# A state space layer for four batches: a loop with cleared semaphores rewritten as straight code

### Which function is being tuned?

```python
def _layernorm(x, axis=-1, eps=1e-05): ...

def _L0_attn_ref(hidden_states, in_proj_w, conv_w, conv_b, A_log, dt_bias, D, norm_w, out_proj_w):
    # HIDDEN 256, INTER 512, HEADS 32 of 16, STATE 128, CONV_K 4; hidden_states (4, 512, 256)
    proj = hidden_states @ in_proj_w.T
    gate, hBC, dt = split(proj, [INTER, INTER + CONV_DIM])
    hBC = silu(causal depthwise conv of hBC over the sequence + conv_b)
    xs, B, C = split(hBC, [INTER, INTER + STATE])
    A = -exp(A_log)
    dt = clip(softplus(dt + dt_bias), 0, 100)
    xdt, Ad = xs * dt, A * dt                     # then cut into chunks
    L = exp(_segment_sum(Ad))                     # decay between two positions of a chunk
    G = einsum("bclhn,bcshn->bclsh", C, B)
    Y_diag = einsum("bclsh,bcshp->bclhp", G * L, xdt)
    states = einsum("bclhn,bclhp->bchpn", B * decay_states, xdt)   # carried from chunk to chunk
    Y_off = einsum("bclhn,bchpn->bclhp", C, carried states) * exp(A_cum)
    y = (Y_diag + Y_off + D * xs) * silu(gate)
    y = y * rsqrt(mean(y * y) + EPS) * norm_w
    return y @ out_proj_w.T

x = hidden_states
x = x + _layernorm(_L0_attn_ref(_layernorm(x), ...))    # the layer that the diff touches
x = x + _layernorm(_L0_ffn_ref(_layernorm(x), ...))     # attention and 32 experts, 4 per token
```

### Which lines change?

The three stages become one block: the four batches are written out one behind the other, and every semaphore counts on through all of them, so nothing is cleared and no barrier is left. ORDER changes: convolutions and their taps now lie among the segment sums, the transposed rows (xnT) of the batch after next and the rows of x (xT) stand at the end of a batch, ahead of or beside the output product. The normalised rows xn are made at the end of the batch before by VectorE, those of batch 0 by ScalarE. x is loaded once, straight into the tile x1 that takes the result. The norm of the output works on PSUM with the root folded in, and its result is added to x1 within the next batch's segment sums. The copies of B and C go, two buffers in turn take their place; the decay sums use bf16 masks with the step split in three parts; GpSimd clears xbd in place of VectorE.

```diff
-        x_sb = sb("x_sb", [P, NT, HID])
...
-        ORDER = [("dec", 0)] + [("seg", i) for i in range(6)] + [("xnT0", 0), ("xnT1", 0), ("seg", 6), ("dt", 0)]
-        ORDER += [("seg", 7), ("seg", 8), ("conv", 4), ("seg", 9), ("seg", 10), ("conv", 5)]
-        ORDER += [("seg", 11), ("seg", 12), ("conv", 0), ("seg", 13), ("st", 0), ("seg", 14), ("st", 1), ("seg", 15)]
-        ORDER += [("st", c) for c in range(2, NCH - 1)] + [("dT", 0), ("off", 0), ("dT", 1), ("diag", 0), ("off", 1)]
-        ORDER += [("conv", 1), ("dT", 2), ("diag", 1), ("bT", 0), ("off", 2), ("dT", 3), ("diag", 2), ("conv", 2)]
-        ORDER += [("g", 0), ("off", 3), ("x0", 0), ("x0", 1), ("diag", 3), ("conv", 3), ("gate", 0), ("gate", 1)]
-        ORDER += [("yT", c) for c in range(INTER // P)] + [("gate", 2), ("gate", 3)]
-        ORDER += [("out", 0), ("out", 1)] + [("xT", t) for t in range(NT)]
...
+        reader = {"xnT": (xnT_ok, NK, 1), "dt": (z_ok, 1, 1), "conv": (tap, NC, TAPS - 1), "gate": (sg_ok, NT, 1),
...
+        ORDER = [("dec", 0), ("seg", 0), ("seg", 1), ("seg", 2), ("conv", 4), ("seg", 3), ("seg", 4), ("conv", 5)]
+        ORDER += [("seg", 5), ("seg", 6), ("dt", 0), ("seg", 7), ("conv", 0), ("seg", 8), ("seg", 9), ("conv", 1)]
+        ORDER += [("seg", 10), ("seg", 11), ("seg", 12), ("conv", 2), ("seg", 13), ("seg", 14), ("seg", 15), ("conv", 3)]
+        ORDER += [("st", 0), ("st", 1), ("dT", 0), ("st", 2), ("st", 3), ("off", 0), ("diag", 0), ("dT", 1), ("st", 4)]
+        ORDER += [("off", 1), ("st", 5), ("gate", 0), ("diag", 1), ("st", 6), ("off", 2), ("dT", 2), ("gate", 1)]
+        ORDER += [("off", 3), ("diag", 2), ("bT", 0), ("dT", 3), ("g", 0), ("diag", 3), ("gate", 2), ("gate", 3)]
+        ORDER += [("x0", 0), ("x0", 1), ("xnT", 0), ("xnT", 1)] + [("yT", c) for c in range(INTER // P)]
+        ORDER += [("xT", t) for t in range(NT)] + [("out", 0), ("out", 1)]
...
+        def free_no(name, b, i=0):
+
+            each, m = reader[name][1:]
+            return m * (b * each + (CONV_ORDER.index(i) if name == "conv" else i) + 1)
...
+                step(pool.memset(xbd[:], 0.0))
+                for b in range(BATCH):
+                    if b == LAST:
+                        att.gpsimd_first(pool)
+                    pool.wait_ge(xtok_ok, NT * (b + 1))
+                    pool.wait_ge(ad_ok, b + 1)
+                    if b:
+                        full(pool, "dT", b - 1, NT - 1)
...
+                    pool.wait_ge(dsuf_ok, b + 1)
+                    if b:
+                        full(pool, "out", b - 1, 1)
...
+                def load_x(b0, b1, ready):
+                    sp.dma_start(x1[:, b0 * NT * HID:b1 * NT * HID].rearrange("p (t h) -> p t h", h=HID),
+                                 x[b0 * SEQ:b1 * SEQ, :].rearrange("(t p) h -> p t h", p=P)).then_inc(ready, 16)
...
+                load_x(1, 2, x_in1)
+                sp.dma_start(w_out[:], woutT.rearrange("(k p) n -> p k n", p=P)).then_inc(w_out_ok, 16)
+                load_x(2, BATCH, x_rest)
+                front_done(sp)
+                sp.wait_ge(adp_ok, BATCH)
+                att.sync_early(sp)
...
+                    elif name == "dec":
+                        for q, mask in enumerate((tri[:], suf[:], half[:, 0, :], half[:, 1, :])):
+                            for part in range(3):
+                                m = te.matmul(to[:, q * P:(q + 1) * P], mask, adq[:, part, :, :].rearrange("p t h -> p (t h)"),
+                                              start=part == 0, stop=part == 2)
...
-                        elif name == "dec":
-                            rhs = ad[:].rearrange("p t h -> p (t h)")
-                            te.matmul(to[:, 0:P], tri[:], rhs, start=True, stop=True)
-                            te.matmul(to[:, P:2 * P], suf[:], rhs, start=True, stop=True)
-                            for q in range(2):
...
+                def shift(b):
+                    act.wait_ge(b_shift, 2 * (b + 1))
+                    for t in range(NT):
+                        act.activation(x_tile(b, t), x_tile(b, t), ACT.Identity, bias=b_off[:, t:t + 1]).then_inc(moved, 1)
...
+                rstd(0)
+                act.wait_ge(f_shift, 1)
+                for t in range(NT):
+                    act.activation(xn[:, t, :], x_tile(0, t), ACT.Identity, bias=f_off[:, t:t + 1],
+                                   scale=f_rstd[:, t:t + 1]).then_inc(xn_ok, 1)
...
-                        act.activation(b_cur[:], btok[:], ACT.Copy).then_inc(handed, 1)
-                        act.activation(c_cur[:], xc[:, 5, :], ACT.Copy).then_inc(handed, 1)
...
+                def normed(b):
+                    dve.wait_ge(f_rstd_ok, b + 1)
+                    full(dve, "xnT", b - 1, NK - 1)
+                    for t in range(NT):
+                        dve.tensor_scalar(xn[:, t, :], x_tile(b, t), f_mv[:, t, 0:1], f_rstd[:, t:t + 1],
+                                          ALU.subtract, ALU.mult).then_inc(xn_ok, 1)
...
+                def out_stats(b):
+                    for t in range(NT):
+                        full(dve, "out", b, t // 2)
+                        dve.bn_stats(b_st6[:, t, :], product(b, t)).then_inc(b_stat, 1)
...
+                def out_scale(b):
+                    dve.wait_ge(b_rstd_ok, b + 1)
+                    dve.tensor_tensor(b_scale[:], b_rs[:], b_rstd[:], ALU.mult).then_inc(b_shift, 1)
+                    dve.wait_ge(b_shift, 2 * b + 1)
+                    dve.scalar_tensor_tensor(out=b_off[:], in0=b_mv[:, :, 0], scalar=-1.0, in1=b_scale[:], op0=ALU.mult,
+                                             op1=ALU.mult).then_inc(b_shift, 1)
+
+                def out_sum(b):
+                    for t in range(NT):
+                        dve.wait_ge(moved, NT * b + t + 1)
+                        dve.scalar_tensor_tensor(out=x_tile(b, t), in0=product(b, t), scalar=b_scale[:, t:t + 1],
...
+                for b in range(BATCH):
+                    F, N = b < LAST, b + 2 < BATCH
+                    f = b + 1
+                    if b:
+                        out_stats(b - 1)
+                    suffix(b)
+                    mt_part(b, 0, 1)
+                    if b:
+                        out_scale(b - 1)
+                    mt_part(b, 1, 3)
+                    if b:
+                        out_sum(b - 1)
...
+                        taps(f, 4)
+                    else:
...
+                    mt_part(b, 3, 5)
+                    if F:
+                        taps(f, 5)
+                    if N:
+                        stats(b + 2)
+                    mt_part(b, 5, 7)
+                    if F:
+                        step_sum(f)
+                    else:
...
+                    mt_part(b, 7, 8)
...
+                        step_one(f)
+                        taps(f, 0)
+                    mt_part(b, 8, 10)
...
+                        taps(f, 1)
+                    mt_part(b, 10, 13)
...
+                        taps(f, 2)
+                    mt_part(b, 13, 16)
...
+                        taps(f, 3)
+                    else:
...
+                    for c in range(3):
+                        state(b, c)
+                    across(b, 0)
+                    state(b, 3)
+                    state(b, 4)
+                    gated(b, 0)
+                    across(b, 1)
+                    state(b, 5)
+                    gated(b, 1)
+                    state(b, 6)
+                    across(b, 2)
+                    gated(b, 2)
+                    across(b, 3)
+                    gated(b, 3)
...
+                        within_chunk(f)
+                    else:
+                        for k in range(NK):
+                            att.vector_xT0(dve, k, where("x0", b, k))
+                        att.vector_low(dve)
+                    if N:
+                        normed(b + 2)
...
+                        step_rest(f)
+                        step_size(f)
+                        decay_parts(f)
...
-            if not last:
-                clear(nc, s)
-
-        stage(None, 0, setup=True)
-        with nc.Fori(0, BATCH - 1) as b:
-            stage(b, b + 1)
-        stage(BATCH - 1, None, last=True)
```

More of the change, by code:

```diff
@@ new lines, in mamba_phase @@
+        ORDER += [("xT", t) for t in range(NT)] + [("out", 0), ("out", 1)]
+        work = [(n, 0, i) for n, i in SETUP] + [("xnT", 1, k) for k in range(NK)]
+        for b in range(BATCH):
+            for n, i in ORDER:
+                if n == "x0":
+                    work += [(n, b, i)] if b == LAST else []
+                elif n == "xnT":
+                    work += [(n, b + 2, i)] if b + 2 < BATCH else []
+                elif n in FRONT:
+                    work += [(n, b + 1, i)] if b < LAST else []
+                else:
+                    work.append((n, b, i))
@@ new lines, in mamba_phase, with freed, where, fill @@
+        at = {w: k for k, w in enumerate(work)}
+        def free_no(name, b, i=0):
```

(285 more changed lines are left out.)

968 lines of the change are left out of this document (458 added, 510 removed).

### What does the profiler show before the change?

One profiled execution on the slowest core, in us unless ns is written; L12 is line 12 of the kernel. 1 busy time (PEld: TensorE's weight loads), 2 busy tenths in 40 slices (PEclk: granted clock), 3 DMA queues, 4 the chain that ended last, 5 costly groups with the idle time before them and its releaser, 6 DMA issues.

```text
span 1243.6 us, 21854 instructions
## 1 busy us (share of the span) xinstructions
PE 1091.7 (88%) x7137; PEld 845.3 (68%) x7137; DVE 867.0 (70%) x2008; ACT 687.1 (55%) x1733; POOL 414.2 (33%) x469
## 2 busy tenths in 40 slices
PE   3678778778779799999999999999999986999994
PEld 2364554554647588877888788877888863888873
DVE  6669568579587777767787687876978653333776
ACT  1544434434544577666666576665767841555564
POOL 8040130130231522313227222372223605455552
PEclk9879879879898899999999999999999987999997
DMA  2000100100330991000001000010000473655774
GB/s 79 0 18 2 34 1 0 34 0 0 122 134 18 199 198 29 7 1 1 1 1 60 10 1 1 1 69 1 1 1 14 165 310 102 203 159 165 250 261 153
DMA packets 52622, 87.21 MB, mean 70 GB/s; under 512 B 5424, under 2 KB 43568, under 8 KB 51760
## 3 DMA queue, kind: packets, MB, share of 16 engines
q1 hardware_dynamic: 44848, 65.00, 18.2%
q0 software_dynamic: 7680, 21.01, 4.7%
HBM read 48.17 MB, written 37.83 MB: 69 GB/s over the span
## 4 chain that ended last, share of the span: by engine, by line
PE 58%; DVE 6%; POOL 3%; ACT 2%; issue 2%; DMA 1%; ACTq 0%; DVEq 0%; POOLq 0%; SPq 0%
PE bank L1516 8%; PE bank L1517 8%; PE bank L1518 8%; PE bank L2037 7%; PE bank L1566 7%; PE bank L1591 6%; PE bank L1578 5%; PE bank L2051 3%; PE bank L2027 2%; PE bank L1568 1%; ACT pr L1706 1%; POOL xs L1094 1%; PE bank L2045 1%; PE bank L424 1%; PE bank L1628 1%
## 5 line engine op out<-in xcount | busy, mean ns | idle before, releaser
L1706 ACT ACTIVATE pr<-bank,nmax 128x512 f32<-128x512 f32 (+3 forms) x256 | 131.4, 525 | 128.1 <-DVE nmax L1818 127.9
L1910 POOL TENSOR_TENSOR qT<-rc,rs 128x512 f32<-128x512 f32 x64 | 82.3, 1286 | 278.2 <-DVE rs L1781 278.2
L1713 ACT ACTIVATE pr<-pr,rrec 128x512 f32<-128x512 f32 (+3 forms) x256 | 122.9, 551 | 25.4 <-DVE rrec L1824 25.3
L2011 POOL DMA_INDIRECT ys<-yo,goal_u x96 | 93.1, 970 | 82.0 <-ACT yo L2074 46.8
L1566 PE MATMUL bank<-kT,qT 128*128 128x384 f32 (+2 forms) x384 | 112.3, 410 | 4.6 <-DVE oT L1835 3.0
L1818 DVE TENSOR_REDUCE nmax<-bank 128x1 f32<-128x512 f32 (+3 forms) x256 | 108.4, 483 | 11.4 <-PE bank L1568 9.7
L2037 PE MATMUL bank<-w_all,e_xT 128*128 x384 | 104.5, 396 | 1.1 <-ACT e_xT L2062 1.0
L1591 PE MATMUL bank<-pt,v 128*128 128x384 f32 (+2 forms) x384 | 93.6, 379 | 0.0
L277 POOL TENSOR_TENSOR xbd<-xtok,dt 64x1024 f32<-64x1024 f32 x16 | 30.9, 1930 | 184.8 <-POOLq L81 183.9
L1591 PEld LDWEIGHTS bank<-pt,v 128*128 128x128 f32 x384 | 72.7, 189 | 26.5
L1578 PE MATMUL bank<-ident,pr 128*128 128x128 f32 x640 | 82.1, 273 | 5.7 <-ACT pr L1706 3.5
(11 more groups left out here) (368 smaller groups left out, 2893.6 us busy)
## 6 DMA issues: line engine op xcount, KB each, us to landing
xs<-zeros SPq DMA_DIRECT2D x2, 6168.0 KB, 51.7
w_all<-in_we SPq DMA_DIRECT2D x4, 3072.0 KB, 14.5
xin<-xs SPq DMA_DIRECT2D x23, 514.0 KB, 4.1
yg<-ys SPq DMA_DIRECT2D x16, 512.0 KB, 6.8
x_sb<-in_x_in SPq DMA_DIRECT2D x4, 512.0 KB, 4.0
y<-in_x_in SPq DMA_DIRECT2D x4, 512.0 KB, 3.8
raw_wq<-in_wq SPq DMA_DIRECT2D x1, 2048.0 KB, 8.2
x<-x1d SPq DMA_DIRECT2D x4, 512.0 KB, 7.2
```

The costliest lines, as they stand in the source:

```text
L1706: act.activation(pr[:, n % 2, P_AT[i]:P_AT[i] + (i + 1) * P], score_place(n, i), ACT.Exp, bias=nmax[:, n % 2, i:i + 1], accum_out=rsum[:, ...
L1713: act.activation(a, a, ACT.Copy, scale=rrec[:, n % 2, i:i + 1]).then_inc(p_ok, 1)
L1910: i = pool.tensor_tensor(dst, rc[:, m % 2, :], rs[:, m % 2, :], ALU.add)
L2011: pool.indirect_dma_start(out=ys[:, :], out_offset=bass.IndirectOffsetOnAxis(ap=goal_u[:, i // LOADS % 4, i % LOADS:i % LOADS + 1], axis=0 ...
```

### How long did it take before?

| | us |
|---|---|
| time, median of 3 runs | 1246.66 |
| the runs | 1243.72 to 1246.77 |
| the profiled execution's own time | 1245.37 |
| its span | 1243.6 |
| busy: TensorE | 1091.7 (88%) |
| busy: VectorE | 867.0 (70%) |
| busy: ScalarE | 687.1 (55%) |
| busy: GpSimd | 414.2 (33%) |

### What was expected?

The prediction took TensorE's busy 70.0 us as the floor of a 91.3 us pass. It summed 15 us in each of three passes, 45, and 10 in the setup to 55 us: 1192 us, between 1172 and 1216.

### Faster or slower?

New time over old: 0.9523, so faster.

The kernel fell from 1246.72 us to 1186.96 us (medians of four runs each; 1185.5 to 1187.68 after): a ratio of 0.9523, 95% interval 0.9504 to 0.9542, about 60 us. The profiled execution after has a span of 1184.9 us. Its busy time by stretch answers to the earlier trace rows; stretches begin at the decay sums of a batch, the last one at the first product of attention. Columns: stretch, us, busy time (instructions) of TensorE, weight load, VectorE, ScalarE, GpSimd, then granted clock, DMA share, GB/s.

The account below looks back on a forecast made before the run.

Parts of the forecast that it names:

- The normalised rows: In each pass, TensorE's waits of 5.1 and 3.2 us for VectorE's tiles, held up by GpSimd, were to go.
- 8.0 us a pass were to go with the barrier: In each pass, TensorE's 8.0 us wait at the barrier that clears the semaphores was to go.
- 1.3 us a pass were taken back: In each pass, small VectorE operations that now meet GpSimd's products were to cost 1.3 us of the 16.3 us gained.
- way to the other side: In-order VectorE makes TensorE wait: a pass costs 63.7 plus some 30 us, 94 us; time near 1256 us; slower: 0.04.
- TensorE's own busy 70.0 us were taken for a floor: In a pass of 91.3 us, TensorE's busy 70.0 us were to allow a gain of at most 21 us.
- Nothing was counted for the last batch: In the last batch, no gain was expected, since its chain of states and gated tiles stays.
- The setup: Before the loop: some 12 us of held-up rows and 7 us of barrier go, but taps may wait; counted 10 us.

### Why was the prediction right, and where its terms were wrong?

The forecast was 1192 us, within 1172 to 1216 us; measured were 1186.96 us. The main cause of the 60 us is that two kinds of waiting left TensorE's path. VectorE's normalised rows no longer run against GpSimd: with GpSimd alone told to wait there, the old order took 1208.56 us in place of 1248.09 us, 39 us less. And the norm of a batch's output no longer stands alone behind TensorE's last product: in the new order, freed of the hold-up named next, the kernel took 1163.94 us, and 1188.19 us with that tail and a meeting of all four engines put back behind each batch. Of these 24 us, TensorE's waits at the three joints between the batches are 15 us; the others are in part its lower clock behind the waits and in part not explained. Against both gains stands a hold-up that the new order makes itself, 23 us: 1186.96 us, and 1163.94 us with one wait on GpSimd that removes it. The three sizes come from two different orders and are not a sum.

- **The normalised rows were said to come slowly because VectorE's tiles end where GpSimd's instructions end.** Right, and shown: with two waits put on GpSimd and nothing else changed, the four tiles fell from 13.2 us (setup) and 7.8 us (third pass) to 1.4 us each time. In the third pass of the kernel before, the first two tiles end at 255.0 and 258.7 us, each within 0.2 us of the end of one of GpSimd's two products, and the last two, with GpSimd done, are quick (VectorE's, then GpSimd's timeline):

```profile
251.60 3.44 DVE L693 TENSOR_SCALAR xn<-x_sb,f_mv,f_rstd 128x256 f32<-128x256 f32 x1
254.97 3.76 DVE L693 TENSOR_SCALAR xn<-x_sb,f_mv,f_rstd 128x256 f32<-128x256 f32 x1
258.65 0.72 DVE L693 TENSOR_SCALAR xn<-x_sb,f_mv,f_rstd 128x256 f32<-128x256 f32 x2
```
```profile
251.22 3.68 POOL L281 TENSOR_TENSOR xds<-xtok,dsuf 128x2048 f32<-128x2048 f32 x1
254.85 3.72 POOL L284 TENSOR_TENSOR xd<-xtok,dsk 128x2048 f32<-128x2048 f32 x1
```

On the SBUF ports the Trainium skill ("SBUF — State Buffer", section "Who interferes with whom") says that GpSimd shares a port pair with VectorE, that `tensor_scalar` can run in a mode that takes it, and that whoever issues first holds it for the whole instruction. The trace agrees: these held tiles end where a GpSimd instruction ends.
- **8.0 us a pass were to go with the barrier.** They went, but the barrier was only part of them. At the third joint of the kernel before TensorE idled 7.6 us. The first 4.1 us went by until VectorE had ended the norm of the output and added it to x, and 3.5 us lay between that and TensorE's next product, for the clearing and the meeting:

```profile
238.35 1.42 DVE L830 TENSOR_TENSOR x<-y 128x256 f32 x4
```
```profile
243.32 0.80 PE L387 MATMUL bank<-ad,tri 128*128 128x128 f32 x2 [7.63 <-PEq L81]
```

A second clearing with its barrier in the old order added 2.1 to 3.3 us to each wait and 4.5 us in all to the time. A meeting of TensorE, VectorE and ScalarE without clearing, put back into the new order, cost nothing measurable (1187.49 us against 1186.96 us). With the tail put back there too, TensorE idled 5.0 us at each of three joints.
- **1.3 us a pass were taken back for small VectorE operations that meet GpSimd's products.** Mis-sized, and the prediction names no row for it: TensorE waited 7.7, 7.7 and 8.8 us in the three batches that finish an earlier output, 23 us of the kernel's time. Two operations on 128x4 elements, of 0.15 us when GpSimd is kept away, took 3.3 and 3.6 us, since each lost what was left of a GpSimd instruction. The prediction's way to the other side, in which VectorE's fuller line makes TensorE wait, named the right engine, but the line was not too full: with one wait on GpSimd TensorE's wait fell to 1.2 us in the second pass.
- **TensorE's own busy 70.0 us were taken for a floor that allows at most 21 us a pass.** Wrong as a floor: the pass of batch 0, which has no hold-up, fell by 23.1 us, to 67.0 us, with TensorE busy 62.4 us where it had been 69.8 us. With the hold-up removed the three passes took 66.2, 67.4 and 64.8 us. TensorE's idle time in them is 16.3 to 16.6 us less than before, just what the prediction counted away in waits, and its busy time, which the prediction held fixed, 7.4 to 8.0 us less. The busy time had itself been lengthened by the waiting: the mean granted clock was 0.86 in each pass before and is 0.97 to 1.00 in these. Some 1.2 us of the fall belong to the decay sums, now in bf16 (1.9 us before, 0.7 us after, in batch 2). But in the old order too, with its products unchanged, the wait on GpSimd alone took TensorE's busy time in the first pass from 69.8 to 66.5 us, at a clock of 0.91. The product for the step sizes, 16 instructions, shows the two levels in the second pass: before, behind the waits of 5.1 and 3.2 us for the rows, at a granted clock of 0.50 (1.2 GHz), and after, at 1.00 (2.4 GHz):

```profile
170.54 3.56 PE L364 MATMUL bank<-w_in,xnT 128*128 128x32 f32 x16
```
```profile
134.69 1.92 PE L409 MATMUL bank<-w_in,xnT 128*128 128x32 f32 x16
```

- **Nothing was counted for the last batch.** Wrong by 8.9 us. It has the same hold-up, which put TensorE 8.8 us back; with one wait on GpSimd the batch took 58.8 us in place of 64.4 us. Then its output product waits 8.0 us for ScalarE: VectorE had the last gated tile done at 309.2 us, but ScalarE split weights of attention first and made the copies at 316.8 us. With the splitting moved behind the copies the kernel took 1182.45 us, 4.5 us less.
- **The setup**, forecast at 10 us, gave 13.2 us.

So the passes gave 55 us where 45 us were forecast, and the last batch, of which nothing was expected, took 9 us back. The total came near by luck as well as by its mechanism: the passes of batches 1 and 2, at 15.6 and 16.7 us, match the forecast 15 us only because TensorE's shorter busy time and the hold-up, about 8 us each, cancel. How much of the rest belongs to the order within the segment sums, to the clearing that went, to the bf16 decay sums and to ScalarE's part in the setup was not separated and stays open.

### What carries over to other kernels?

An engine's slow instruction on an ordinary shape is read beside the other engines' timelines: if it ends where GpSimd's instruction ends, one wait that makes GpSimd start later may be worth a good part of what a new order gives (here 39 us in the old order and 23 us in the new), and the smallest operations on the path lose the most for their size. Before a barrier is blamed for a wait, ask what serial work stands in front of it; with that work moved into the next batch, a meeting of three engines at the same place was free. Busy time is no floor where the clock falls in the waits.

### What did the runs show of the hardware that had not been expected?

Operations of 128x4 elements can each cost nearly a whole GpSimd instruction: 3.3 and 3.6 us beside products of 3.7 us. Between two GpSimd products only one of VectorE's operations got in: b_scale ended at 122.9 us, with xds, and b_off, which waited for it, found xd already running and ended with that. Not every operation is held: in the setup one with two inputs in SBUF ran at its usual 0.29 us beside GpSimd's memset, and another, which took 0.28 us elsewhere, took 3.86 us beside a selection that reads SBUF (VectorE's, then GpSimd's timeline of the changed kernel):

```profile
16.90 0.29 DVE L786 SCALAR_TENSOR_TENSOR az<-z 128x128 f32<-128x128 f32 x1
...
24.77 3.86 DVE L795 SCALAR_TENSOR_TENSOR et<-u,et 128x128 f32<-128x128 f32 x1
```
```profile
16.71 3.52 POOL L297 MEMSET segm<- 128x4096 bf16 x1
...
24.43 4.07 POOL L300 TENSOR_SCALAR_AFFINE_SELECT segm<-segm 128x4096 bf16<-128x4096 bf16 x1
```

The same section of the Trainium skill's page "SBUF — State Buffer" draws this line: an instruction with two SBUF inputs "contends with a GpSimd instruction that reads SBUF, not with one that only writes it"; these two agree. The taps, with one input in PSUM, kept their 2.3 us for three throughout, beside GpSimd's products too.
